# Loads, transposes and the first value products reordered at the head of a one-core fusion block

### What is the reference?

```python
h = patches @ W                                # 512 image tokens, 768 features = six chunks of 128
h = concatenate([h, txt], axis=1)              # 1,536 tokens of 256
x = layernorm(h)
for W in (Wq, Wk, Wv):                         # three branches
    y = x @ W.T
    hn = batchnorm(y, over all 1,536 tokens) * gamma + beta
    branch = sigmoid(4 * (hn - 1))
...                                            # attention, projection, residual, ternary feed-forward
```

### Which lines change?

The load of the first embedding chunk is split in two (tokens 256 to 511 with the matrix rows, then tokens 0 to 255), and TensorE takes the tiles of that chunk in the order 2, 3, 0, 1. The first text load goes behind three embedding chunks, the second behind five. TensorE embeds five chunks instead of four ahead of the first text transposes. The transposes of the second text group go behind the two value products of the first group. VectorE normalises the image group before, and no longer after, it writes the low parts of the second text group.

```diff
+HALF_CHUNK = GROUP // 2
...
+            def load_first_half():
+                sp.dma_start(embed[:, 0, HALF_CHUNK:], embed_in[0, :, HALF_CHUNK:]).then_inc(first_half_loaded, 16)
+                sp.dma_start(embed[:, 0, 0:HALF_CHUNK], embed_in[0, :, 0:HALF_CHUNK]).then_inc(embed_loaded[0], 16)
...
-            load_embed(0)
+            load_first_half()
             load_embed(1)
+            load_embed(2)
             load_text(0)
-            load_embed(2)
+            load_embed(3)
+            load_embed(4)
             load_text(1)
-            load_embed(3)
             sp.dma_start(squares[:, :], squares_in).then_inc(identity_loaded, 16)
-            load_embed(4)
             load_embed(5)
...
             def embed_chunk(f):
-                pe.wait_ge(embed_loaded[f], 16)
-                for t in range(IMAGE_TILES):
+                for t in range(IMAGE_TILES) if f else (2, 3, 0, 1):
+                    if f == 0:
+                        pe.wait_ge(first_half_loaded if t > 1 else embed_loaded[0], 16)
+                    elif t == 0:
+                        pe.wait_ge(embed_loaded[f], 16)
...
-            for f in range(4):
+            for f in range(5):
                 embed_chunk(f)
             pe.wait_ge(identity_loaded, 16)
             xnT_group(first)
-            embed_chunk(4)
             embed_chunk(5)
-            xnT_group(second)
             pe.wait_ge(w_qkv_lo_ready, 1)
             pe.wait_ge(xT_lo_ready, 2)
             qkv(V, 0, first)
             qkv(V, 1, first)
+            xnT_group(second)
             pe.wait_ge(xT_lo_ready, 4)
             qkv(V, 0, second)
...
             norm_statistics(0, 2, image, embedded=True)
+            dve.wait_ge(embed_ready, IMAGE_TILES)
+            normalise(0, 2, image)
             for k in range(DIM_CHUNKS):
                 xT_lo("xnT", xnT_hi, xnT_lo, DIM_CHUNKS + k, k, second)
-            dve.wait_ge(embed_ready, IMAGE_TILES)
-            normalise(0, 2, image)
```

More of the change, by code:

```diff
@@ L284, in block @@
         constants_loaded, proj_bias_loaded = sem("constants_loaded"), sem("proj_bias_loaded")
+        first_half_loaded = sem("first_half_loaded")
         embed_loaded = [sem(f"embed_loaded{f}") for f in range(PATCH_CHUNKS)]
```

### What does the profiler show before the change?

One profiled execution on the slowest core, in us unless ns is written; L12 is line 12 of the kernel. 1 busy time (PEld: TensorE's weight loads), 2 busy tenths in 40 slices (PEclk: granted clock), 3 DMA queues, 4 the chain that ended last, 5 costly groups with the idle time before them and its releaser, 6 DMA issues.

```text
span 137.5 us, 2253 instructions
## 1 busy us (share of the span) xinstructions
PE 130.7 (95%) x838; PEld 115.9 (84%) x838; DVE 110.0 (80%) x252; ACT 68.5 (50%) x100; POOL 49.4 (36%) x65
## 2 busy tenths in 40 slices
PE   7999999999996799989999999999999999999992
PEld 7886888887784589979999588888799999999991
DVE  0059987989998798996799959999889878995721
ACT  3000496996854891860203555769693534651000
POOL 1005020047949406300202079108894892030000
PEclk9999999999999999999999999999999999999999
DMA  4999970000000000000000000000000111112122
GB/s 164 306 379 405 422 301 16 0 2 0 0 0 0 5 2 0 0 0 5 0 0 0 0 0 7 0 0 0 0 7 0 38 38 38 43 38 76 38 81 76
DMA packets 4299, 8.55 MB, mean 62 GB/s; under 512 B 576, under 2 KB 2624, under 8 KB 4032
## 3 DMA queue, kind: packets, MB, share of 16 engines
q1 hardware_dynamic: 4288, 8.41, 16.7%
HBM read 6.83 MB, written 1.57 MB: 61 GB/s over the span
## 4 chain that ended last, share of the span: by engine, by line
PE 72%; DVE 10%; DMA 6%; ACT 3%; POOL 3%; issue 2%; SPq 2%; POOLq 0%; DVEq 0%
PE psum L416 29%; PE psum L422 9%; PE psum L511 8%; PE psum L512 8%; DMA embed<-embed_in 6%; PE psum L482 5%; PE psum L447 5%; PE psum L540 4%; PE psum L432 4%; DVE bn_stats L918 4%; POOL bn_rstd L809 3%; ACT act_qkv L684 2%; DVE bn_slope L947 1%; DVE bn_shift L952 1%; DVE xnT_lo L910 1%
## 5 line engine op out<-in xcount | busy, mean ns | idle before, releaser
L416 PE MATMUL psum<-down_sign,gT_hi 128*128 128x256 f32 x96 | 23.6, 286 | 0.0
L416 PE MATMUL psum<-down_sign,gT_lo 128*128 128x256 f32 x96 | 23.3, 283 | 0.0
L511 PE MATMUL psum<-up_sign,x2T_hi 128*128 128x512 f32 x48 | 19.6, 408 | 0.0
L717 ACT ACTIVATE gT_hi<-psum,columns 128x512 fp32r<-128x512 f32 x24 | 15.1, 688 | 8.1 <-PE psum L422 8.1
L804 POOL TENSOR_TENSOR norm_rstd<-norm_var,minus_half 128x4 f32<-128x4 f32 x6 | 6.3, 1049 | 35.5 <-DVE norm_var L893 35.5
L512 PE MATMUL psum<-up_sign,x2T_low 128*128 128x512 f32 x48 | 18.8, 392 | 0.0
L416 PEld LDWEIGHTS psum<-down_sign,gT_lo 128*128 128x128 f32 x96 | 18.4, 191 | 0.1
L416 PEld LDWEIGHTS psum<-down_sign,gT_hi 128*128 128x128 f32 x96 | 18.3, 191 | 0.1
L1005 DVE SCALAR_TENSOR_TENSOR gT_lo<-psum,columns,gT_hi 128x512 fp32r<-128x512 f32 x24 | 16.8, 742 | 1.9 <-ACT gT_hi L717 1.9
L712 ACT ACTIVATE g<-psum 128x1024 f32<-128x1024 f32 x12 | 12.3, 1027 | 9.9 <-PE psum L512 8.6
L684 ACT ACTIVATE act_qkv<-psum,bn_shift,bn_slope 128x512 f32<-128x512 f32 x18 | 12.7, 775 | 8.3 <-DVE bn_shift L952 8.3
(11 more groups left out here) (92 smaller groups left out, 273.9 us busy)
## 6 DMA issues: line engine op xcount, KB each, us to landing
embed<-embed_in SPq DMA_DIRECT2D x6, 384.0 KB, 7.2
out<-h SPq DMA_DIRECT2D x12, 128.0 KB, 1.7
h<-text_in SPq DMA_DIRECT2D x2, 512.0 KB, 7.0
w_up<-w_up_in SPq DMA_DIRECT2D x1, 1024.0 KB, 9.9
w_down<-w_down_in SPq DMA_DIRECT2D x1, 1024.0 KB, 11.9
w_qkv<-w_qkv_in SPq DMA_DIRECT2D x1, 512.0 KB, 8.7
w_qkv<-w_qkv_in SPq DMA_DIRECT2D x1, 256.0 KB, 8.0
w_proj<-w_proj_in SPq DMA_DIRECT2D x1, 256.0 KB, 12.1
```

Source lines behind the costliest of these rows:

```text
L416: last = pe.matmul(dst, stationary, moving, start=(i == 0), stop=(i == len(pairs) - 1))
L511: pe.matmul(bank, x2T_hi[:, k, at], w, start=(k == 0), stop=False)
L717: act.activation(gT_hi[s % 2][:, c, :], full(("gT", c, order[s])), ACT.Copy, scale=ln_w[:, c:c + 1])\
```

### How long did it take before?

| what | before |
|---|---|
| time, median of 3 (lowest to highest) | 139.32 us (139.11 to 139.35) |
| the profiled execution's own time | 139.3 us |
| its span in the profile | 137.5 us |
| PE busy | 130.7 us, 95% |
| DVE busy | 110.0 us, 80% |
| ACT busy | 68.5 us, 50% |
| POOL busy | 49.4 us, 36% |
| read from HBM, nearly all of it before 21 us | 6.83 MB |

### What happened to the run time?

Change in run time: +2.6%.

| what | before | changed |
|---|---|---|
| time, median of 4 | 139.23 us (139.11 to 139.35) | 143.02 us (142.03 to 143.11) |
| ratio of the times, 95% interval | 1 | 1.0256 (1.0209 to 1.0303) |
| the profiled execution's time, its span | 139.3, 137.5 us | 143.07, 141.2 us |
| PE busy, DVE busy | 130.7, 110.0 us | 130.9, 110.0 us |

The change costs 2.6%, 3.8 us. No engine has more work: the busy times agree to 0.2 us, the time went into waits.

A forecast was written before the change was run, and what follows sets the result against it. The prediction took TensorE to bound the kernel, VectorE close behind. From 139.3 us it added 3.2 for the third value product's later end and took 0.4 back, giving 142.1 us, range 140.6 to 143.2.

The forecast's parts named there:

- The kernel is bound by TensorE and closely by VectorE here, and the change removes little: Whole kernel: TensorE bounds, VectorE close behind; load waits removed are a few tenths, second group's transposes, about 0.9 us, only move.
- The second text load lands 1.9 us later, for 0.79 MB at 412 GB/s: Load queue: two more embedding chunks go ahead of the second text load, landing near 12.2 instead of 10.27 us.
- The rate of 412 GB/s: Load queue: the rate at which the 0.79 MB of extra chunks was taken to delay the second text load.
- The low parts of the first group come at 18.8 us and the first product 0.4 us later than now: Ahead of the first value product: VectorE's normalising ends near 16.8, low parts follow by 18.8 us, product about 0.4 later.
- The prediction's own 0.4 us: First value product: starts about 0.4 us later than now because the first group's low parts come late.
- The third product waits about 2 us, its low parts come at 24.5: Behind the second group's transposes, ending near 22.5 us: low parts expected at 24.5, TensorE idle for 2 us.
- The two reasons given: Third product's low parts: 1.5 us behind the last transpose as in the image group; VectorE also normalises the image, near 23.3.
- The third product ends 3.2 us late: Third value product: ends near 25.9 instead of 22.7 us; image transposes and all that follows shift with it.
- VectorE or TensorE takes 0.4 us back later: After the third product: VectorE, nearly full up to 46 us, can't catch up much; 0.4 us taken back.
- The other side that the prediction named: Text load hardly later, later slack and waits (1.6 us) swallow new idle, load waits vanish: 138.9 us; chance of faster 0.06.

### Why was the prediction right in kind and 0.9 us low?

The main cause, shown: the third value product was put directly behind the transposes whose high and low parts it reads. Two kernels show it that differ in this alone (both are the changed kernel with VectorE's old order): 142.75 us with the transposes directly ahead of that product, 140.41 with them in their old place, 2.34 us less. With the old order of loads, the transposes behind and VectorE's new order on top of the split load took 141.26 us against 139.39 with the split load alone, 1.87 us more, and TensorE stood idle for 1.57 us ahead of that product. Putting back only VectorE's order (142.75 us against 143.02, within the spread of runs) gave next to nothing. The late text loads with the five chunks are the second cause: with them, but the transposes in their old place, it took 140.41 us, 1.02 more than the split alone. The split load is the third: 0.47 us. With 1.87 for the first, the sum is 3.36 us of the 3.79 measured. By the end of the third product in the profiled executions it is 1.87, 1.19 and 0.40 us, 3.46 of 3.60. The rest was not isolated, and is no larger than the spread of single runs.

Point by point:

- *The kernel is bound by TensorE and closely by VectorE here, and the change removes little.* Held. TensorE waited 0.3 us for loads before and 0.2 after; its busy time was 130.7 and 130.9 us.
- *The second text load lands 1.9 us later, for 0.79 MB at 412 GB/s.* The mechanism held, the size was short: it landed at 12.58 instead of 10.27 us, 2.3 later. The missing 0.4 us is the split load, which the sum left out: one more issue of 0.42 us on SyncE ahead of everything. Alone it moved the second text load from 10.27 to 10.67 us. The landing also varies by itself: in another kernel with the same loads it was 12.27. That the bytes queued ahead set the landing agrees with the Trainium skill, DMA: Bandwidth & Descriptors, section "Queues, rings and completion order": on each DMA engine descriptors are taken in ring order.
- *The rate of 412 GB/s.* It held in the changed kernel as well, which moved 412 GB/s between 9 and 10 us. The Trainium skill, the same page, section "Where 436 GB/s comes from", gives about 358 GB/s as HBM's limit for one core, half of what two cores share, and says that it binds such loads; with one core at work the measured rate is higher, and it decides.
- *The low parts of the first group come at 18.8 us and the first product 0.4 us later than now.* They were done at 19.01 and the product started at 19.12, 0.5 us after the 18.59 that the prediction counted from, and 0.8 us after its first record in the kernel before (18.34). In the kernel before these low parts were done at 16.87, 1.7 us before TensorE came to them, and that slack took up most of the 2.3 us. The prediction's own 0.4 us did not reach its next step: it had two products end near 21.6 us, which is 18.8 and two thirds of 4.13; counted from 18.59 and 0.4 it is 21.7, and the transposes' first record stood at 21.93.
- *The third product waits about 2 us, its low parts come at 24.5.* Measured 1.71 us and 24.61. The two reasons given, the round trip behind the transposes and VectorE's normalising of the image, do not add up but run side by side. Normalising ended 0.24 us after ScalarE's first high part was ready (23.41 against 23.17), so it was the last to hold the low parts; but with VectorE's old order the wait for low parts went only from 2.5 to 2.4 us in total, as the transposes' path holds them nearly as late.
- *The third product ends 3.2 us late.* It was 3.60. The product started 0.16 us later than the expected 24.5, and in the chain it took 1.66 us, where a third of the unbroken 4.13 is 1.38: after idle time its first records can't overlap the work ahead, as the first product's did before (18.34 against 18.59).
- *VectorE or TensorE takes 0.4 us back later.* This step failed. The delay was 3.60 us at 26, 3.59 at 28.7 and 3.63 at 46.8 us, and 3.7 in the span. TensorE's later waits of 1.2 and 0.9 us, for ScalarE's sigmoids and value copies, are as long in the changed kernel as before: they hang on VectorE's statistics, which were delayed by the same amount. A wait whose releaser is late too is no slack.

The sum 139.3 + 3.2 - 0.4 = 142.1 us thus lacked 0.4 us for the end of the third product and took 0.4 off for nothing; with both mended it is 142.9, against 143.02 measured. The other side that the prediction named, that later waits swallow the new one, did not come about at all.

### What carries over to other kernels?

Count, from transposes to the product that reads their result, the whole round trip over the other engines (here ScalarE's high and VectorE's low parts, 1.5 us behind the last transpose), and keep at least as much independent TensorE work between them; bringing two products forward to fill a place costs that round trip if nothing is left to stand in it. A load that TensorE doesn't wait for can still be on the way to what it waits for: the low parts made from the text had 1.7 us of slack, and a load 2.3 us later used it up. And here later idle time absorbed none of the delay, because its releaser was delayed too; what releases each later wait can be read from the kernel before.

### What did the runs show of the hardware?

- Splitting a load wasn't free though the bytes were the same. Each of SyncE's first six issues took 0.38 to 0.43 us with the split, and the loads behind it landed later by about as much (0.37 us at the fourth chunk, 0.40 at the second text load).
- SyncE's issues were not all alike. The second text load, the eighth in the queue of the changed kernel, took 1.64 us to issue (4.04 us above); in the kernel before the seventh, a small load of 128 KB, took 1.37 us. What holds them was not tried.
- TensorE's first embedding products ran slowly for a time that differs between kernels: their records took 634 ns each at first and about 380 ns later, from about 7 us on in the kernel before, from about 5.5 us in the changed one, and nearly from the start (382 ns before 4.7 us) in the one with the old order of loads and the transposes behind. The granted clock stood at 1.00 (its upper level, 2.4 GHz) in the rows of these stretches in every one. In both kernels of the comparison TensorE still waited for the fourth chunk's load (until 11.31 and 10.28 us), so I see no part of it in the result. Its cause stays open.
